# A metaformer of eight images on one core: preparation and feed-forward woven into other stages, 7 + 21 sampled tiles, all loops written out

## The chip, the core and the metric

One core of a Trainium2 chip runs the whole program. The metric is the time of one execution on the device in microseconds; the profile is of one further execution. PE is the matrix engine, DVE the vector engine, ACT the scalar engine, POOL the GpSimd engine, SP the engine that issues the plain transfers.

## The reference, cut to what matters

```python
# x: (8, 56, 56, 64); per image N = 3136 tokens of C = 64
x = x + mixer(ln_c(x))      # t = x W; sim = relu(xn xn^T)^2, 3136 x 3136; y = sim t
t = t + moe(ln_t(t))        # 16 experts of 128, all computed: w3(silu(w1 x) * (w2 x)),
                            # weighted by the top two of a softmax gate
x = x + deform_conv(ln_c(x))# 3x3: a small convolution gives 18 offsets and 9 masks a token;
                            # 9 taps, each a bilinear mean of 4 pixels; then 576 -> 64
t = t + ffn(ln_t(t))        # gelu, 64 -> 256 -> 64, kept for the 1567 tokens with the
                            # highest router weight, times that weight
```

## The kernel before, in words

An image is 28 tiles of 112 tokens (two image rows), or 7 chunks of 4 tiles (448 columns). Work on image k runs beside the deformable convolution of image k-1, whose tiles are called sampled tiles here.

*Sampled tile.* GpSimd gathers, for each of 9 taps, 112 rows of 4 pixels x 64 channels out of `corner_table` in HBM (`gather_tile`, nine indirect transfers) into one of two buffers `G`. DVE's `weigh` has five pieces: three products with `corner_w`, two sums; the last gives `value` and frees the buffer for the tile after the next. PE's `sample` has four stages (transposes and products) with ACT's `sample_evac` between them, and DVE's `sample_add` adds the result to `xB`.

*Order on each engine for an image k with back (k > 0) and next (k < 7):*

1. `mixer`: two halves of the columns. A half has 7 bodies, a body 8 steps. A step is two blocks of scores on PE (`sims`), relu on ACT, squares on DVE (steps 1, 2, 4, 5, 7) or ACT (0, 3, 6), and on PE `mix`, which sums into `Y0`, `Y1`. Every body carries one sampled tile: 14 tiles per mixer (`MIX`, `MIX_FIRST` give the steps). At a half's end PE's products with `w_mix` are added to the input on DVE (`x1`, line 510).
2. The norm before the MoE, the logits, and `gate` on DVE; the shares are transposed to `dT`.
3. `experts_chunk`, 7 chunks of 16 experts: PE `up`, `spread`, the down product, `collect`; ACT silu; DVE the hidden product (line 579) and the scaled one (575); at the end the addition to `x1` (591, 593). With back, each chunk carries two sampled tiles: 14.
4. After the MoE: the convolution's norm of image k, `ffn(k - 1)` on PE and ACT, the feed-forward's norm of `xB`, transposes, the offset convolution (126 products of 448 columns), `positions` and `corners` on DVE up to `geo_done` (line 639), the norm of image k+1 and its transposes into the three stacks of the mixer. `geo_done` and the table's eight writes release the gathers of image k.

After image 7 come `ffn(7)`, the 28 tiles of its convolution beside a search for the router's threshold, the last norm and feed-forward, and the outputs.

Images 1 to 6 are one `Fori` loop on every engine; inside it the mixer's bodies 2 to 5 of each half are a `Fori` over pairs, the chunks 0 to 5 another, GpSimd's tiles another. Addresses come from registers there. For each tile GpSimd copies the nine indices of a tile to `index_now` and makes two one-element additions (`step`, line 326).

## Time and profile before

| | |
|---|---|
| three runs | 5343.38, 5344.97, 5354.42 us (median 5344.97) |
| the profiled execution | 5344.59 us, its span 5342.8 us |
| granted PE clock, mean | 0.839 of full |
| PE, PE's weight loads | 3931.8 us (74%), 2154.5 us (40%), x23964 each |
| DVE, ACT, POOL | 3282.9 (61%), 2524.7 (47%), 2450.1 (46%) |
| chain that ended last | PE 37%, POOL 25%, issue 16%, DVE 11% |

A busy share is that of the whole span. "issue" in the chain is time in which an engine waited for nothing that the profile shows. The profile's own start is the first instruction.

### The profile page before, as it was taken

What the parts mean: (1) busy time and instruction counts of PE and PEld (TensorE: products, weight loads), DVE (VectorE), ACT (ScalarE), POOL (GpSimd) and SP (SyncE); (2) the same over time, 40 slices, a digit from 0 to 9 for tenths busy, and PEclk for the clock granted to TensorE, in tenths of its full rate; (3) what the DMA queues carried; (4) which work ended last, traced back from release to release, by engine and by line L of the source; (5) the groups of instructions that cost most, each with busy time, mean ns of one, the idle gap of its engine ahead of it and who ended that gap; (6) DMA issues with size and microseconds to landing.
All of it is one profiled execution on the core that took longest, in us unless ns stands there. A gap on an engine that the chain in (4) does not pass through costs nothing.

```text
span 5342.8 us, 75215 instructions
## 1 busy us (share of the span) xinstructions
PE 3931.8 (74%) x23964; PEld 2154.5 (40%) x23964; DVE 3282.9 (61%) x4487; ACT 2524.7 (47%) x4177; POOL 2450.1 (46%) x2694
## 2 busy tenths in 40 slices
PE   6887777878688786878688786877778786883222
PEld 3433444444334443444344453344434443342112
DVE  5455556665567556665577656675567655664554
ACT  5655554456445553456444564455544554451001
POOL 0000864447352763527553573526643473416780
PEclk9898888979799897989799897988899897985555
DMA  2001221122112221122211321122211321124261
GB/s 60 7 0 29 72 62 41 45 76 62 43 57 56 68 62 42 54 64 62 54 53 36 88 62 44 57 61 63 61 47 39 81 62 41 51 57 95 76 146 39
DMA packets 351180, 303.37 MB, mean 57 GB/s; under 512 B 281424, under 2 KB 285888, under 8 KB 350944
## 3 DMA queue, kind: packets, MB, share of 16 engines
q0 software_dynamic: 96768, 231.34, 14.8%
q1 hardware_dynamic: 254176, 68.98, 6.1%
q8 instruction: 137, 2.24, 0.2%
q14 instruction: 99, 0.81, 0.0%
HBM read 252.58 MB, written 47.60 MB: 56 GB/s over the span
## 4 chain that ended last, share of the span: by engine, by line
PE 37%; POOL 25%; issue 16%; DVE 11%; another core or an unknown queue 3%; ACT 3%; DVEq 3%; DMA 1%; POOLq 0%; ACTq 0%; SPq 0%
PE PS L1123 33%; POOL G L339 23%; PE PS L1275 3%; DVE work L579 1%; POOL pool_cell L326 1%; ACT work L1003 1%; DVE st L356 1%; PE PS L1162 1%; DVE small L575 1%; DVE small L522 1%; DVE tmp L424 1%; DVE xm L409 1%; POOL index_now L335 1%; DVE smallc L356 1%
## 5 line engine op out<-in xcount | busy, mean ns | idle before, releaser
L339 POOL DMA_INDIRECT G<-corner_table,index_now x2016 | 2296.9, 1139 | 619.6 <-issue 599.8
L326 POOL TENSOR_TENSOR pool_cell<-pool_cell 112x1 f32<-112x1 f32 x448 | 112.5, 251 | 2099.0 <-DVE value L393 978.3
L944 ACT ACTIVATE work<-PS 112x784 f32<-112x784 f32 x896 | 723.3, 822 | 655.6 <-PE PS L1123 302.3
L387 DVE TENSOR_TENSOR G<-G,corner_w 112x768 f32<-112x768 f32 x672 | 634.0, 952 | 477.5 <-DMA G<-corner_table,index_now 476.9
L1003 ACT ACTIVATE work<-PS,descale 128x448 f32<-128x448 f32 x896 | 566.5, 633 | 688.2 <-PE PS L1123 553.5
L579 DVE SCALAR_TENSOR_TENSOR work<-PS,descale,work 128x448 f32<-128x448 f32 x896 | 597.9, 681 | 423.0 <-ACT work L1003 280.2
L1123 PE MATMUL PS<-xn_hl,xn_hh 128*112 128x392 f16 x1792 | 646.2, 361 | 266.8 <-ACT work L944 192.1
L478 DVE TENSOR_TENSOR work<-work 112x784 f32<-112x784 f32 x560 | 540.9, 973 | 421.3 <-PE PS L1123 309.1
L1123 PE MATMUL PS<-work,xj 112*64 112x392 f32 x3584 | 744.7, 530 | 0.0
L1123 PE MATMUL PS<-xn_hl,xn_ll 128*112 128x392 f16 x1792 | 622.6, 347 | 0.0
L1123 PEld LDWEIGHTS PS<-xn_hl,xn_hh 128*112 (+1 forms) x1792 | 243.6, 136 | 625.1 <-issue 312.5
L1123 PE MATMUL PS<-work,w3s 128*64 128x448 f32 x1792 | 462.2, 595 | 32.3 <-DVE small L575 28.5
L1123 PE MATMUL PS<-xn_hl,w1h 128*128 (+1 forms) x896 | 334.5, 373 | 180.0 <-DVE work L579 121.8
L1123 PE MATMUL PS<-ident,split 112*128 112x112 f16 x1344 | 130.1, 268 | 314.1 <-DVE split L434 215.6
L1123 PEld LDWEIGHTS PS<-work,xj 112*64 112x64 f32 x3584 | 276.5, 145 | 207.7 <-issue 169.8
L1008 ACT ACTIVATE small<-PS 128x448 f32<-128x448 f32 x448 | 242.7, 542 | 247.6 <-PE PS L1123 213.0
L1123 PE MATMUL PS<-xn_hl,w1l 128*128 (+1 forms) x896 | 333.3, 372 | 0.0
L1123 PE MATMUL PS<-xn_hl,w2l 128*128 (+1 forms) x896 | 333.0, 372 | 0.0
L1123 PE MATMUL PS<-xn_hl,w2h 128*128 (+1 forms) x896 | 332.9, 372 | 0.0
L391 DVE TENSOR_TENSOR G<-G 112x1152 f32<-112x1152 f32 x224 | 305.0, 1362 | 20.1
L575 DVE TENSOR_TENSOR small<-PS,small 128x448 f32<-128x448 f32 x448 | 276.5, 617 | 61.5 <-PE PS L1123 35.7
L929 ACT ACTIVATE val_cm<-PS 128x448 f32<-128x448 f32 x224 | 121.0, 540 | 388.2 <-PE PS L1162 340.3
(234 smaller groups left out, 5593.4 us busy)
## 6 DMA issues: line engine op xcount, KB each, us to landing
G<-corner_table,index_now POOLq DMA_INDIRECT x2016
corner_table<-xln SPq DMA_DIRECT2D x64, 392.0 KB
xin<-x SPq DMA_DIRECT2D x8, 784.0 KB, 6.2
yw_scratch<-yw SPq DMA_DIRECT2D x8, 784.0 KB, 9.4
x_scratch<-xB SPq DMA_DIRECT2D x7, 784.0 KB, 8.1
corner_table<-G SPq DMA_DIRECT2D x4, 841.0 KB, 7.0
x<-x_scratch SPq DMA_DIRECT2D x4, 784.0 KB
split<-yw_scratch SPq DMA_DIRECT2D x4, 784.0 KB
```

What stands on the lines that cost most here:

```text
L326: GP.tensor_tensor(pool_cell[:, cell:cell + 1], pool_cell[:, 0:1], pool_cell[:, 0:1], ALU.add).then_inc(s["pool_step"], 1)
L339: GP.indirect_dma_start(G[0:TP, q, tap * 4 * C:(tap + 1) * 4 * C], None, table, bass.IndirectOffsetOnAxis(ap=index_now[:, q, tap:tap + 1], ...
L387: V.tensor_tensor(g, g, bc(w, 2, C), ALU.mult)
L391: V.tensor_tensor(g[:, :, 0:2, :], g[:, :, 0:2, :], g[:, :, 2:4, :], ALU.add)
L478: V.tensor_tensor(sq[:, u % 4], relu[:, u % 2], relu[:, u % 2], ALU.mult).then_inc(s["sq_dve"], 1)
L575: V.tensor_tensor(scaled_y[:, p % 2, :], Y0[:, 0:CW], share[:, p % 2, :], ALU.mult).then_inc(s["scaled_done"], 1)
L579: V.scalar_tensor_tensor(hid[:, e % 4, :], S[2 + e % 2][:, 0:CW], descale[:, MOE2:MOE2 + 1], silu[:, e % 2, :], ALU.mult, ALU.mult).then_i ...
L944: A.activation(relu[:, u % 2], PS[u % 2][0:TP, :, 0:IW], ACT.Relu).then_inc(s["relu_done"], 1)
L1003: A.activation(silu[:, e % 2, :], S[e % 2][:, 0:CW], ACT.Silu, scale=descale[:, MOE1:MOE1 + 1]).then_inc(s["silu_done"], 1)
L1008: A.activation(share[:, e // 2 % 2, :], Y1[:, 0:CW], ACT.Copy, scale=1.0 / XS).then_inc(s["share_ready"], 1)
L1123: return P.matmul(o, a, b, start=start, stop=stop, skip_group_check=True)
L1275: ins = P.matmul(D1[0:TP, t * 128:(t + 1) * 128], scaled_y[:, p % 2, t * TP:(t + 1) * TP], ident[:, :], start=p == 0 and t == 0, stop=p == ...
```

## The change

- *After the MoE* only the two centerings of the norms (`geo_center`, `ffn_center`), the last sampled tile and the stacks of the next image are left.
- *Norm of the next image*: in seven pieces, one at expert 14 of each chunk on DVE (`norm_piece`), with ACT's square at chunk 2, a square root (and two table loads) at chunk 3, casts at chunk 5.
- *Preparation* of the convolution and of the feed-forward (`prepare`) of image k-1: spread by a hand-written table over bodies 0 to 6 of image k's mixer, on DVE, ACT and PE, in banks `D0` and `D1`. `geo_done` is at body 6. For the last image it runs by itself.
- *`ffn(k - 1)`* stands on PE and ACT between the logits and the dispatch, while DVE runs `gate`; `ffn_weigh` is at expert 8 of chunk 0.
- *Sampled tiles*: 0 to 6 are weighed in bodies 7 to 13, sampled one body later; the MoE's chunks take three each (21: tiles 6 to 26, weighing 7 to 27), tile 27 follows the chunks.
- PE's first stage of a tile also waits for the addition of the tile before (`conv_added`).
- All `Fori` loops but ACT's in the closing part are written out; GpSimd gathers straight from `index`, without the copy and the two steps.
- SP writes the table and stores `xB` of image k-1 at the start of image k, before it loads image k+1. Each norm has its own semaphores.

```diff
-MIX_FIRST = dict(own=(1, 2, 3, 4, 4), sample=(5, 6, 7, 7), evac=(5, 6, 7), add=7, weigh=(5, 6, 7, 7, 7))
-MOE_SAMPLE, MOE_EVAC, MOE_ADD, MOE_WEIGH = (0, 2, 4, 6), (2, 4, 6), 7, (1, 3, 4, 5, 7)
+MIX_FIRST_WEIGH = (3, 4, 5, 6, 7)
+MOE_TILES, MOE_STRIDE = 3, 5
+MOE_SAMPLE, MOE_EVAC, MOE_WEIGH, MOE_ADD = (0, 2, 3, 4), (2, 3, 4), (0, 1, 2, 3, 4), 5
...
 # SP, image
+                if has_back:
+                    write_table(k - 1)
+                    store_x3(k - 1)
                 if has_next:
                     sp.wait_ge(s["x1_added"], 4 * (k + 1))
                     load_x(k + 1)
-                write_table(k)
...
 # GpSimd
-            with pool.Fori(0, B) as b:
+            for b in range(B):
                 pool.wait_ge(s["geo_done"], b + 1)
                 pool.wait_ge(s["table_written"], (b + 1) * 128)
...
+                for t in range(T):
+                    if t >= 2:
+                        pool.wait_ge(s["valued"], b * T + t - 1)
+                    for tap in range(TAPS):
+                        col = t * TAPS + tap
+                        GP.indirect_dma_start(G[0:TP, t % 2, tap * 4 * C:(tap + 1) * 4 * C], None, table,
+                                              bass.IndirectOffsetOnAxis(ap=index[:, col:col + 1], axis=0)).then_inc(gath[t % 2], 16)
...
 # DVE
+            def take_x2(f):
+                dve.wait_ge(s["x3_stored"], 16 * (f + 1))
+                V.tensor_copy(xB[:, :, :], x1[:, :, :])
...
+            def prepare(i, j, u):
+                if (j, u) == (0, 3):
+                    ln_var("g", i, tmp, 0, LNC_EPS)
+                if (j, u) == (0, 6):
+                    ln_var("f", i, split_f, 1, LNT_EPS)
+                if (j, u) == (1, 0):
+                    ln_scale("g", i, xln, 0)
+                if (j, u) == (1, 3):
+                    split_l("g", i, 0)
+                if (j, u) == (1, 6):
+                    ffn_scale(i)
+                if (j, u) == (2, 0):
+                    add_skip(i)
+                if (j, u) == (3, 0):
+                    split_l("f", i, 1)
+                if (j, u) == (3, 6):
+                    take_x2(i)
+                if (j, u) == (5, 0):
+                    positions_floor(i)
+                if (j, u) == (5, 3):
+                    positions_part()
+                if (j, u) == (5, 6):
+                    corners_index(i)
+                if (j, u) == (6, 0):
+                    corners_weights()
...
+                            if back and j < OWN:
+                                prepare(k - 1, j, u)
+                            if back and j > OWN and u == MIX["add"]:
+                                sample_add(k - 1, mixer_tile(j) - 1)
+                            for piece in range(5):
+                                if back and j >= OWN and (MIX_FIRST_WEIGH if j == OWN else MIX["weigh"])[piece] == u:
+                                    weigh(k - 1, mixer_tile(j), piece)
...
+                    for i in range(MOE_TILES if back else 0):
+                        for piece in range(5):
+                            if e == MOE_STRIDE * i + MOE_WEIGH[piece]:
+                                weigh(k - 1, moe_tile(c, i) + 1, piece)
+                    if back and c == 0 and e == 8:
+                        ffn_weigh(k - 1)
+                    if has_next and e == 14:
+                        norm_piece(k + 1, c)
...
 # PE
+                    if n > 1:
+                        pe.wait_ge(s["conv_added"], n - 1)
...
+                if back:
+                    ffn(k - 1, (s["sm_shift"], k + 1))
                 pe.wait_ge(s["disp_split"], k + 1)
...
+                for stage in range(4):
+                    if back:
+                        sample(k - 1, TILE_LAST, TILE_LAST % 2, stage)
+                    if has_next and stage < 3:
+                        stacks(k + 1, stage * NCH, (stage + 1) * NCH)
```

On ACT, `prepare` has the squares at body 0, two square roots there, the casts and the table's copy at body 1 and 2, seven evacuations of the padded image from body 1 to 2, the offsets at bodies 3 and 4, the masks at (4, 6), and the seven `xf` evacuations at bodies 5 and 6; on PE the transposes and the offset products stand beside them, the latter in parts of three taps at bodies 3 and 4.

## Rows read from the trace of the kernel before

**Rows 1.** Stretches: A:B, length, busy us (instructions) of PE, loads, DVE, ACT, POOL, clock, DMA, GB/s.
```profile
58.00:141.00 83.00, 82.32 (x449) 40.68 (x448) 34.86 (x36) 62.50 (x84) 0.00 (x0) 0.99 0.11 42
...
471.00:523.00 52.00, 22.35 (x252) 14.59 (x253) 35.30 (x42) 28.47 (x46) 0.00 (x0) 0.67 0.27 62
2372.00:2493.00 121.00, 101.61 (x571) 55.49 (x570) 72.61 (x82) 69.42 (x105) 97.32 (x103) 0.91 0.25 73
2495.00:2619.00 124.00, 102.36 (x589) 58.75 (x587) 69.10 (x79) 69.08 (x105) 80.90 (x81) 0.88 0.20 59
2619.00:2669.00 50.00, 17.85 (x149) 14.39 (x149) 26.41 (x38) 17.64 (x29) 9.85 (x12) 0.54 0.18 37
2669.00:2884.00 215.00, 187.34 (x1020) 87.46 (x1020) 151.69 (x228) 94.66 (x181) 112.34 (x132) 0.93 0.18 53
...
2914.00:2981.00 67.00, 43.14 (x468) 33.59 (x467) 51.76 (x57) 43.32 (x68) 5.80 (x9) 0.77 0.35 82
4497.00:4759.00 262.00, 219.09 (x1187) 102.98 (x1188) 174.15 (x261) 110.81 (x211) 102.36 (x132) 0.93 0.15 44
...
4808.00:5214.00 406.00, 124.88 (x657) 83.29 (x655) 202.12 (x321) 35.67 (x91) 306.73 (x336) 0.52 0.44 105
```

**Rows 2.** The instruction that ends `corners`, whole run: count, durations, first and last start.
```profile
L639 DVE MEMSET cnt<- x8: 68/68/68, 516.7 to 4808.0; 112x12 uint32 x8
```

**Rows 3.** Timeline: ends of chunks, image 0 (first two) and image 4 (start, us).
```profile
417.38 0.42 DVE L593 TENSOR_TENSOR x<-x,PS 112x256 f32 x1
444.51 0.42 DVE L593 TENSOR_TENSOR x<-x,PS 112x256 f32 x1
...
2701.53 0.42 DVE L593 TENSOR_TENSOR x<-x,PS 112x256 f32 x1
...
2883.73 0.42 DVE L593 TENSOR_TENSOR x<-x,PS 112x256 f32 x1
2913.24 0.42 DVE L593 TENSOR_TENSOR x<-x,PS 112x256 f32<-112x256 f32 x1
```

**Rows 4.** Timeline between image 4's halves; and the larger instruction queue's packets, MB, share.
```profile
2494.71 3.59 PE L1123 MATMUL PS<-w_mix,small 64*112 64x64 f32 x28 [0.64 <-ACT small L993]
...
2501.58 0.62 DVE L510 TENSOR_TENSOR x<-xin,PS 112x448 f32<-112x448 f32 x1 [10.10 <-remote]
2506.58 0.62 DVE L510 TENSOR_TENSOR x<-xin,PS 112x448 f32<-112x448 f32 x1 [4.38 <-remote]
...
q8 instruction: 137, 2.24, 0.2%
```

**Rows 5.** Timeline, one sampled tile in the second mixer half: ninth gather, first and last piece.
```profile
2568.90 0.93 POOL L339 DMA_INDIRECT G<-corner_table,index_now  x1 [0.30 <-issue]
...
2571.72 0.96 DVE L387 TENSOR_TENSOR G<-G,corner_w 112x768 f32<-112x768 f32 x1 [5.16 <-DMA G<-corner_table,index_now]
...
2584.24 0.76 DVE L393 TENSOR_TENSOR value<-G 112x576 f32<-112x576 f32 x1
```

**Rows 6.** GpSimd's gathers in 2495:2619, 2669:2884 and 4843:5210: busy, mean ns, idle before.
```profile
L339 POOL DMA_INDIRECT G<-corner_table,index_now x62 | 74.0, 1194 | 19.6 <-issue 18.9
...
L339 POOL DMA_INDIRECT G<-corner_table,index_now x99 | 106.6, 1077 | 29.8 <-issue 29.5
...
L339 POOL DMA_INDIRECT G<-corner_table,index_now x232 | 270.5, 1166 | 68.3 <-issue 64.7
```

**Rows 7.** The stacks' transposes (timeline), and two groups of the stretch 2914:2971.
```profile
2357.32 8.55 PE L1123 MATMUL PS<-ident,split 112*128 112x112 f16 x84 [8.94 <-DVE split L430]
...
L1123 PE MATMUL PS<-padded,offh 128*32 128x448 f16 x63 | 7.6, 424 | 2.8 <-ACT padded L1021 2.8
...
L356 DVE TENSOR_REDUCE st<-tmp 112x28 f32<-112x1792 f32 x2 | 4.0, 2012 | 0.0
```

**Rows 8.** Timeline: `ffn`'s first product on PE, and DVE's first read of its result.
```profile
2305.15 0.35 PE L1123 MATMUL PS<-xf,f1h 128*128 128x448 f16 x1
...
2324.90 0.31 DVE L651 TENSOR_SCALAR w_all<-PS,descale,brc 112x28 f32 x1 [0.50 <-PE PS L1123]
```

More of the change, by code:

```diff
@@ L978, in mixer @@
                     relu_step(g0, 0)
-                    def body(j, v, first, last):
-                        mixer_body(g0 + j * SPB, hn * BPH + j, hn, (k - 1, j + half * BPH) if back else None, first, last,
-                                   (1 - v, (j + 1) * JB), MIX_FIRST if first and half == 0 else MIX)
-                    for j in range(2):
-                        body(j, j, j == 0, False)
-                    with act.Fori(1, BPH // 2) as bb:
-                        for v in range(2):
-                            body(bb * 2 + v, v, False, False)
@@ L1003, in experts_chunk @@
                     A.activation(silu[:, e % 2, :], S[e % 2][:, 0:CW], ACT.Silu, scale=descale[:, MOE1:MOE1 + 1]).then_inc(s["silu_done"], 1)
-                    if tiles and e % 8 in MOE_EVAC:
-                        sample_evac(*tiles[e // 8], MOE_EVAC.index(e % 8))
+                    for i in range(MOE_TILES if back else 0):
+                        for stage in range(3):
+                            if e == MOE_STRIDE * i + MOE_EVAC[stage]:
+                                sample_evac(k - 1, moe_tile(c, i), stage)
                     if e % 2:
@@ L1040, in image @@
                     act.wait_ge(s["disp_tr"], k * NCH + c + 1)
-                    A.activation(dT[0:2 * E, c * CW:(c + 1) * CW], (D0, D1, Y0)[c % 3][0:2 * E, 0:CW], ACT.Copy).then_inc(s["disp_cm"], 1)
-                with act.Fori(0, NCH) as c:
-                    experts_chunk(k, c, [(k - 1, c * 2 + 14 + q) for q in range(2)] if back else None)
-                if back:
-                    ffn(k - 1, 0, FFN_CUT[0])
-                square(n0 + 1, tmp, xln)
-                if back:
-                    ffn(k - 1, FFN_CUT[0], FFN_CUT[1])
-                    square(n0 + 2, split_f, xm)
-                    ffn(k - 1, FFN_CUT[1])
@@ L1101, in _ @@
+                A.activation(table_cell[:, 2:3], table_cell[:, 0:1], ACT.Sqrt)
+                for stage in range(3):
+                    if back:
+                        sample_evac(k - 1, TILE_LAST, stage)
+                    if has_next:
+                        stacks(k + 1, stage * NCH, (stage + 1) * NCH)
+            square("n", 0, tmp, xm)
+            norm_std(0)
+            norm_cast(0, 0)
+            norm_cast(0, 1)
+            stacks(0, 0, 3 * NCH)
             act.wait_ge(s["w_loaded"], 16 * 17)
@@ L1102, in _ @@
             act.wait_ge(s["const_done"], 1)
-            image(0, False, True)
-            with act.Fori(1, B - 1) as k:
-                image(k, True, True)
-            image(B - 1, True, False)
+            for k in range(B):
+                image(k, k > 0, k + 1 < B)
+            for j in range(OWN):
+                for u in range(SPB):
+                    prepare(B - 1, j, u)
             ffn(B - 1)
@@ L1249, in mixer @@
                         sims(0, i0 + 4 * IW, 1)
+                    if back and not half:
+                        pe.wait_ge(s["f_cm"], k * NCH)
                     pe.wait_ge(s["z_ready"], k * 2 + half + 1)
@@ L1289, in experts_chunk @@
                         up(e + 2, c)
-                    if tiles and e % 8 in MOE_SAMPLE:
-                        sample(*tiles[e // 8], MOE_SAMPLE.index(e % 8))
+                    for i in range(MOE_TILES if back else 0):
+                        for stage in range(4):
+                            if e == MOE_STRIDE * i + MOE_SAMPLE[stage]:
+                                t = moe_tile(c, i)
+                                sample(k - 1, t, t % 2, stage)
                     if e % 2:
@@ L1313, in experts_chunk, with ffn @@
                     up(1, c + 1)
-            def ffn(f):
+            def ffn(f, taken=None):
                 def up(c):
@@ L1366, in image @@
                     ins.then_inc(s["disp_tr"], 1)
                 pe.wait_ge(s["disp_cm"], (k + 1) * NCH)
-                experts_chunk(k, 0, START, False)
-                def chunk(c, last):
-                    experts_chunk(k, c, [(k - 1, c * 2 + 14 + q, q) for q in range(2)] if back else None, last)
-                if back:
-                    with pe.Fori(0, NCH - 1) as c:
-                        chunk(c, False)
-                else:
-                    chunk(0, False)
-                    with pe.Fori(1, NCH - 1) as c:
-                        chunk(c, False)
@@ L1380, in image @@
[L1380 to L1396 removed]
+                up(0, 0)
@@ L1414, in _ @@
+            stacks(0, 0, 3 * NCH)
             pe.wait_ge(s["w_loaded"], 16 * 17)
             pe.wait_ge(s["const_done"], 1)
-            image(0, False, True)
-            with pe.Fori(1, B - 1) as k:
-                image(k, True, True)
-            image(B - 1, True, False)
+            for k in range(B):
+                image(k, k > 0, k + 1 < B)
             def count(n, columns):
```

986 lines of the change are left out of this document (513 added, 473 removed).

## The prediction

> **What bounds the kernel now.** I read the stretches of the profile first, then the timeline at their borders, then the lists of groups for GpSimd. One core does everything, so the span is the sum of its stages, and a stage is priced by whichever engine ends last in it. A busy share over the whole span (PE's 74%) is a mean over stages with different limits.
>
> The stages of image 4, one with back and next, are in [rows 1]: first mixer half 121 us, second 124, norm, logits and gate together 50, six MoE chunks 215, and 67 for what follows the seventh, which takes 29.5 [rows 3]; the MoE is 245 in all. Image 0 has no tiles to sample; its first mixer half takes 83 with PE busy for 82.3. One image takes (4808.0 - 516.7) / 7 = 613.0 us [rows 2].
>
> Three things are to be seen.
> First, the 67 us after the MoE are a serial stretch: PE 43.1 busy at a granted share of 0.77, DVE 51.8, and GpSimd has nothing to gather (5.8).
> Second, a chunk without tiles takes 27.1 us, the last chunk, with two tiles sampled but written outside the loop and with its gathers already in, takes 29.5, and the five looped ones between them take (2883.73 - 2701.53) / 5 = 36.4 [rows 3]. Two tiles therefore cost 2.4 us of PE, 3 at most if the loop takes something in image 0 too, and the looped chunks lose some 7 to something else. DVE shows what, at the end of a mixer half: PE's last product for `x1` is over at 2498.3 and DVE adds it at 2501.58 and 2506.58, each after an idle time that no engine ended [rows 4]. That is 8 us just behind the exit of a `Fori`. The larger instruction queue fetches 2.24 MB in 137 packets over the run [rows 4]; looped code is asked for again at its jumps.
> The Trainium skill (Runtime: NRT & Kernel Launch, Instruction fetch mechanics) says that sequential code is fetched ahead and a taken branch to a page that is not held makes the engine wait. It would book these 8 us to the loops and none to straight code; the sum below takes them from the rows.
> Third, gathers. A mixer body with a tile waits for them: the ninth gather ends at 2569.83, DVE idles 5.16 us for the DMA until 2571.72, and `value` begins 12.5 us later and takes 0.76 [rows 5]. In the MoE GpSimd is not the bound: it is busy 112.3 us of 215 [rows 1] and pauses 29.8 between gathers [rows 6].
>
> **Price of a gather.** A gather with its pause takes (74.0 + 18.9) / 62 = 1.50 us in the second mixer half, (106.6 + 29.5) / 99 = 1.37 in the MoE, and (270.5 + 64.7) / 232 = 1.44 in the closing part, where DVE weighs without pause for GpSimd [rows 6]. Nine make a tile: 13.5, 12.4 and 13.0. The MoE figure is a mean over gathers with and without a weighing beside them. Gathers are longer where DVE weighs.
> The Trainium skill (GPSIMD Engine Reference, Specifications) names a shared SBUF interface, contended by DVE instructions with two SBUF inputs; `weigh` is such an instruction. By it three weighings a chunk instead of two lengthen the gathers, which speaks against this change; the rows agree with 12.4 against 13.0 to 13.5.
>
> **The change, stage by stage, for an image with back and next.**
>
> *After the MoE, 67 us become 14.* The norm of the next image is now in the chunks; feed-forward, convolution preparation and the norm of `xB` are gone from here. Left are 84 transposes, 8.55 us in one row [rows 7], with ACT's evacuations beside them, one tile's sampling (1.2 to 1.5 on PE), a table load, and the first scores. DVE's two centerings are 4 passes of 2.02 [rows 7], some 9 us, and lie under that. The loop's own jump, part of the 67, goes.
>
> *First half, 121 us become 102.* Seven tiles leave it, so no gather is waited for; what stays is image 0's 83. PE gets the preparation: 28 and 28 transposes (2 x 2.8 by the row of 84), 126 offset products (7.6 us for one kind of 63 with the other kind laid into it, part of it at the low clock; I take 7), 8 small transposes (1): 13.6, and 83 + 13.6 = 96.6. DVE gets about 26 us: its 51.8 after the MoE [rows 1], less some 18 for the next image's norm and `yw`, less 8 for the centerings. DVE used 34.9 of 83 in image 0 [rows 1]. ACT gets some 18 (its 43.3, less 9 for the stacks, 9 for feed-forward, 7 for the norm) beside 62.5. Both have room in sum, but each is an in-order queue: squares stand behind a 2 us pass. A square is due on DVE with gaps of about 2 us on either side of the three that ACT does, and the passes stand in these gaps; I add 5 for misfits. Lower bound 97; upper 125, if DVE's 26 all show. Behind `take_x2` is a wait on a store that stands in SP's queue after eight table writes; DVE would be held with all squares behind it. That is 2.2 bodies (some 30 us) after the table writes start, so it is a near thing, and a part of the 5.
>
> *Second half, 124 us become 104.* Still seven tiles, so still a ring of two buffers: gather 13.5, landing 1.9, then 12.5 + 0.76 for the weighing [rows 5], 0.3 (a pause) to restart: 29 for two tiles, rounded to 14.3 a body. Gathers start at body 6, so the first two bodies do not wait: 13 + 13 + 5 x 14.3, 4 for the turn of the halves, 2 at the end. The small GpSimd steps per tile and the 8 us of DVE at the loop's exit go. (In 4843:5210, 367 us hold 232 / 9 = 25.8 tiles, 14.2 each, of which 13.0 are gathers [rows 6]; of the other 1.2 I book 0.7 to the steps, between 0 and 1.2.) Bounds 96 and 118.
>
> *Norm, logits and gate, 50 us become 58.* One loop exit less: -2. `ffn` now stands between logits and dispatch. It took from 2305.15 to 2324.90 with its norms beside it [rows 8], 19.8, and can begin its second half only behind the exponential (4 us after the logits); PE's granted share is 0.54 there [rows 1], so the first products run at 1.2 GHz. I take 25 us, of which DVE's gate covers 16 (the 21 us from the logits to the first hidden product, less 5 of dispatch); 1 for the order: +10. Bounds +4 and +15.
>
> *MoE, 245 us become 279.* PE: 27.1 + 3 x 1.2 to 1.5 = 31 to 32 a chunk. DVE: 151.7 busy in six chunks [rows 1] is 25.3; a third weighing adds 5 (three products of 0.96, one sum of 1.4, one of 0.76 [rows 5]), a norm piece 2: 32. GpSimd: three tiles. It loses its small steps, so a tile costs 9 gathers + 0.3, and with all five pieces of a weighing always inside one gather I take 13.1 + 0.3 = 13.4, between 12.4 + 0.3 and 13.5 + 0.3: 40 a chunk. So the bound moves to GpSimd. Tiles 7 and 8 are there when the MoE begins; 9 to 27 are 19 gathers: 9.5 (tile 7's weighing, 5 of 16 experts) + 19 x 13.4 + 15 (from the last tile's first piece at expert 10 to the end of the chunk) = 279. At 12.7 it is 266, at 13.8 it is 287. The wait for `conv_added` is new in PE's queue; the add stands right behind one hidden product, so under 1 us and covered by `up`.
>
> Sum, with 2 between the halves: 102 + 2 + 104 + 58 + 279 + 14 = 559, against 613: -54, six times -324. Image 0: 52 after its MoE [rows 1] become 14, +6 for norm pieces in a MoE without tiles: -32. Image 7: halves and norm as above (-41), gate +10, MoE 262 to 279 (+17): -14. Closing part [rows 1]: 28 tiles are paced by GpSimd, busy or pausing 335 of 367 us [rows 6]; 0.7 less per tile: -20. The program's start, the last image's preparation, which now has no mixer to hide in as it had none before, and the last norm I leave as they are. -324 - 32 - 14 - 20 = -390 on the profiled 5344.6 (span 5342.8 and 1.8 around it; the median of the three runs is 5345.0): **4955 us**.
>
> **Rivals.**
> *A, gathers stay at their MoE mean (12.4 + 0.3 or less).* MoE 262 and first half 97: -22 in each of seven images, some 4800. For it: 12.4 in rows 6; against: that mean holds gathers beside an idle or hid-only DVE. Chance 0.14.
> *B, the woven preparation shows.* The order in the queues makes it serial in part: first half 125, gate +15. +28 for seven images, 5150. For it: eight of DVE's passes take 2 us [rows 7], 1.4 steps each; against: PE's own 13.6 gives them room. Chance 0.2.
> *C, slower than before: the unrolled program is fetched too late.* With no loops each engine must fetch all of its code anew, in packets of 16 KB (2.24 MB / 137 [rows 4]), beside the gathers. If a packet costs its engine what DVE lost at the exit, 4 us, then 98 packets on the path undo the 390, and from there it is slower than before; with 125 it is 4955 + 500 = 5455. Against: image 0's 83 with 82.3 busy and the last chunk's 29.5. The Trainium skill (same section) counts 256 instructions to a page of 16 KiB, by which PE's 47,928 would be 187 pages, and says that their crossing is mostly hidden. Chance 0.05.
> *D, the stalls were not the loops'.* The 8 us at the end of each half stay: +16 in each of seven images, 5067; the chunks are at GpSimd's pace anyway. Against: image 0's halves. Chance 0.1.
> The forecast has 0.51.
>
> **Range and chances.** The forecast's own bounds, half of the stage bounds added: 4870 to 5050. To leave out no more than two in ten it takes in D, B's 5150 and A's 4800: 4800 to 5165. This kernel's measurement tells a change above 0.2%, 11 us. Slower needs C or B and the upper bound of every stage: 0.06. Within 0.2%: 0.01. Faster: 0.93.
>
> **What would show it.** Chunks of 38 to 41 us with GpSimd busy without waits for `value`, and DVE waiting for the gather's DMA at piece 0; next `relu` 13 to 16 us after the last chunk; a first half of 97 to 110 without gathers and a second of 100 to 110; logits to the first hidden product 30 us; no idle time on DVE behind `x1` that nothing ended. The prediction is wrong if the first half is over 120, if chunks are under 36 or over 43, or if waits of 4 us that nothing ended stand at even distances in an engine's queue.

## The result and the profile after

The change makes the kernel slower by 1.25%: 5422.45 us (median of 9 runs, 5410.74 to 5437.49) against 5352.18 for the kernel before (median of 10); the ratio is 1.0125, interval 1.0108 to 1.0143. The forecast was 4955 us. The profiled execution took 5411.36 us with a span of 5409.4, 66.6 us more than the span before.

Stretches of the changed kernel (columns as in [rows 1]): image 4's first half, second half, norm to dispatch, six chunks, the seventh, what follows the MoE; then the last image's preparation and the closing part. Each row has the bounds, the length, the busy us (instructions) of PE, its loads, DVE, ACT and GpSimd, PE's clock, the DMA share and GB/s.

```profile
2375.00:2474.00 99.00, 93.77 (x638) 47.44 (x636) 61.61 (x69) 79.19 (x111) 8.72 (x8) 1.00 0.20 49
2476.00:2591.00 115.00, 96.78 (x572) 55.42 (x572) 68.32 (x78) 68.13 (x103) 75.84 (x64) 0.91 0.22 64
2591.00:2656.00 65.00, 42.47 (x346) 36.25 (x345) 29.02 (x43) 28.27 (x43) 7.81 (x9) 0.63 0.14 30
2656.00:2946.00 290.00, 217.41 (x1125) 106.57 (x1122) 193.42 (x279) 104.14 (x205) 175.29 (x160) 0.85 0.23 66
2946.00:2988.00 42.00, 33.25 (x183) 16.97 (x183) 31.20 (x45) 16.95 (x34) 14.00 (x12) 0.86 0.12 35
2988.00:2999.00 11.00, 8.76 (x102) 6.51 (x100) 4.87 (x5) 10.25 (x25) 0.00 (x0) 0.91 0.01 1
4842.00:4897.00 55.00, 30.48 (x293) 19.40 (x294) 33.09 (x39) 29.05 (x43) 0.00 (x0) 0.72 0.32 74
4897.00:5283.00 386.00, 110.76 (x571) 71.52 (x569) 197.83 (x318) 30.18 (x82) 289.51 (x252) 0.51 0.47 110
```

Beside [rows 1]: the first half falls from 121 us to 99, the second from 124 to 115, the stretch after the MoE from 67 to 11, the closing part from 406 to 386. The MoE grows from 245 to 332, norm to dispatch from 50 to 65. The ends of image 4's chunks (start, duration), which answer to [rows 3], are 42.5 to 51.1 us apart:

```profile
2703.97 0.42 DVE L677 TENSOR_TENSOR x<-x,PS 112x256 f32<-112x256 f32 x1
2750.93 0.42 DVE L677 TENSOR_TENSOR x<-x,PS 112x256 f32<-112x256 f32 x1
2798.85 0.42 DVE L677 TENSOR_TENSOR x<-x,PS 112x256 f32<-112x256 f32 x1
...
2945.51 0.42 DVE L677 TENSOR_TENSOR x<-x,PS 112x256 f32<-112x256 f32 x1
2988.00 0.42 DVE L677 TENSOR_TENSOR x<-x,PS 112x256 f32<-112x256 f32 x1
```

No engine is full in them. GpSimd, the bound of the forecast, is busy 175 of 290 us and waits 124 for DVE to free a buffer; DVE waits only 26.6 for gathers (groups of 2656:2946: busy, mean ns, idle before):

```profile
L330 POOL DMA_INDIRECT G<-corner_table,index x160 | 175.6, 1097 | 169.5 <-DVE value L374 123.8 <-issue 45.6
```
```profile
L656 DVE SCALAR_TENSOR_TENSOR work<-PS,descale,work 128x448 f32<-128x448 f32 x97 | 65.8, 679 | 36.8 <-ACT work L1111 20.4 <-issue 16.2
L368 DVE TENSOR_TENSOR G<-G,corner_w 112x768 f32<-112x768 f32 x54 | 51.3, 950 | 26.6 <-DMA G<-corner_table,index 26.6
```

**Where in a chunk.** An average over the 42 chunks of images 1 to 6, from each hidden product on DVE to the next, says at which expert the time lies. A chunk takes 47.3 us. Most steps take 1.4 to 2.7, but the step of expert 10 takes 6.1, that of 13 takes 6.8, that of 14 takes 3.7, and from expert 15 to the next chunk it is 7.2. Two of them can be read in one stretch of the timeline, chunk 2 of image 4:

```profile
2770.56 0.21 DVE L379 TENSOR_TENSOR xB<-xB,PS 112x64 f32<-112x64 f32 x1
2775.41 0.96 DVE L368 TENSOR_TENSOR G<-G,corner_w 112x768 f32<-112x768 f32 x1 [4.64 <-DMA G<-corner_table,index]
...
2781.23 1.36 DVE L372 TENSOR_TENSOR G<-G 112x1152 f32<-112x1152 f32 x1
2786.77 0.68 DVE L656 SCALAR_TENSOR_TENSOR work<-PS,descale,work 128x448 f32<-128x448 f32 x1 [4.18 <-issue]
2787.54 0.76 DVE L374 TENSOR_TENSOR value<-G 112x576 f32<-112x576 f32 x1
2788.22 2.01 DVE L336 TENSOR_REDUCE st<-tmp 112x28 f32<-112x1792 f32 x1
```
```profile
2782.55 0.60 PE L1187 MATMUL PS<-val_cm,dcn 128*64 128x112 f32 x8
...
2783.66 0.35 PE L1187 MATMUL PS<-xn_hl,w2l 128*128 128x448 f16 x1
...
2784.93 0.93 POOL L330 DMA_INDIRECT G<-corner_table,index  x1 [0.30 <-issue]
2785.51 0.26 ACT L947 ACTIVATE val_cm<-PS 128x112 f32<-128x112 f32 x1 [6.14 <-remote]
...
2786.10 0.64 ACT L1111 ACTIVATE work<-PS,descale 128x448 f32<-128x448 f32 x1
```

At expert 10 DVE begins the third weighing and waits 4.64 us for the gathers; PE, whose next product hangs on DVE, stands as long. At expert 13 everything stands: ACT's copy L947 needs PE's product over `val_cm`, which ends at 2783.15, and starts at 2785.51, "remote", that is, a semaphore rose then and no instruction ends near it. The trace's records of the semaphores say more. The update for that product stands at 2785.49, 2.3 us behind it. That of the `up` product which ends at 2784.02 stands at 2787.68, and it comes with those of three later products, four updates within 0.14 us. The tile's ninth gather lands at 2787.35. In chunk 6, where no tile is left to gather, the same copy starts 0.05 us after the same product:

```profile
2977.03 0.60 PE L1187 MATMUL PS<-val_cm,dcn 128*64 128x112 f32 x8
...
2977.68 0.26 ACT L947 ACTIVATE val_cm<-PS 128x112 f32<-128x112 f32 x1 [3.91 <-PE PS L1187]
```

Counted over the six chunks 2656:2946, 22 of PE's 233 recorded updates stand more than 1 us behind the last product that makes them, and none of DVE's 153 and ACT's 158, which all stand 0.01 us behind. In image 0, without gathers, all 479 of PE's stand within 0.03 us. (The records have gaps where gathers run: 38 of PE's 271 updates, 38 of DVE's and 43 of ACT's are missing there, none in image 0.) So **PE's signals come late by some microseconds while gathers run: single ones in between, the others together, soon after a tile's last gather has landed**. The ends of PE's products are modelled by the profile, so it does not tell whether the signal waits or the product itself ends late; PE goes on to start later products before the late update, which speaks for the signal. At expert 14 the norm piece (L336, 2.01) follows.

The same is seen at the turn of the halves, where the forecast had expected nothing:

```profile
2476.17 2.93 PE L1187 MATMUL PS<-w_mix,small 64*112 64x64 f32 x28 [0.73 <-ACT small L1089]
...
2483.51 0.62 DVE L570 TENSOR_TENSOR x<-xin,PS 112x448 f32<-112x448 f32 x1 [11.07 <-remote]
...
2486.03 0.94 POOL L330 DMA_INDIRECT G<-corner_table,index  x1 [0.30 <-issue]
2489.93 0.62 DVE L570 TENSOR_TENSOR x<-xin,PS 112x448 f32<-112x448 f32 x1 [5.80 <-remote]
```

The products are over at 2479.1; the first addition is 4.4 us late, with gathers still being issued, the second 10.8, and 1.4 after the last of 18 gathers issued in a row has landed (2488.51). No loop is near: this is the stall of [rows 4] in a program without a loop there. The trace of before speaks against the loop too. From the first of the last four copies of z on ACT to the end of the second addition it takes 6.3 us at the end of image 0's first half, 7.0 in images 2 and 5, and 11.1 to 14.6 in the five others, behind the same `Fori` each time.

### The profile page after: what moved, and what is told of

Its sections match the earlier page's. It is cut to its first block, busy times and chain, and to the rows that moved or that the text cites. A ratio compares the mean times of both kernels' runs of the same rounds, so it can differ in the third digit from the quotient of the medians.

```text
span 5409.4 us, 63093 instructions
## 1 busy us (share of the span) xinstructions
PE 3985.1 (74%) x23992; PEld 2183.0 (40%) x23992; DVE 3267.8 (60%) x4497; ACT 2499.7 (46%) x4216; POOL 2263.5 (42%) x2021
## 3 DMA queue, kind: packets, MB, share of 16 engines
q0 software_dynamic: 96768, 231.34, 14.6%
## 4 chain that ended last, share of the span: by engine, by line
PE 35%; DVE 16%; POOL 15%; issue 12%; ACT 9%; another core or an unknown queue 5%; DMA 4%; DVEq 3%; SPq 0%; POOLq 0%; ACTq 0%
PE PS L1187 33%; POOL G L330 15%; DVE work L656 3%; DMA G<-corner_table,index 3%; DVEq L370 2%; PE PS L1399 2%; DVE G L372 2%; DVE G L368 2%; DVE value L374 2%; ACT work L1111 1%; ACT work L1048 1%; DVE small L652 1%; DVE st L336 1%; DVE work L559 1%
## 5 line engine op out<-in xcount | busy, mean ns | idle before, releaser
L330 POOL DMA_INDIRECT G<-corner_table,index x2016 | 2262.9, 1122 | 2973.8 <-DVE cnt L519 1339.3
L1187 PE MATMUL PS<-work,w3s 128*64 128x448 f32 x1792 | 528.3, 647 | 163.8 <-DVE small L652 153.0
L1187 PE MATMUL PS<-xn_hl,w1h 128*128 128x448 f16 x896 | 350.3, 391 | 323.2 <-DVE work L656 274.1
L1187 PEld LDWEIGHTS PS<-xn_hl,xn_hh 128*112 128x112 f16 x1792 | 237.0, 132 | 438.2 <-issue 196.2
L1187 PE MATMUL PS<-xn_hl,w1l 128*128 128x448 f16 x896 | 343.9, 384 | 0.0
L1187 PE MATMUL PS<-xn_hl,w2h 128*128 128x448 f16 x896 | 341.0, 381 | 0.0
L1187 PE MATMUL PS<-xn_hl,w2l 128*128 128x448 f16 x896 | 339.8, 379 | 0.0
L1187 PE MATMUL PS<-val_cm,dcn 128*64 128x112 f32 x2240 | 251.8, 299 | 116.5 <-ACT val_cm L947 64.5
L1399 PE MATMUL PS<-ident,small 128*112 128x128 f32 x1792 | 328.6, 316 | 0.6 <-DVE small L652 0.6
L1399 PEld LDWEIGHTS PS<-ident,small 128*112 128x112 f32 x1792 | 254.6, 155 | 105.5 <-issue 84.8
```

Source lines behind the costliest of these rows:

```text
L330: GP.indirect_dma_start(G[0:TP, t % 2, tap * 4 * C:(tap + 1) * 4 * C], None, table, bass.IndirectOffsetOnAxis(ap=index[:, col:col + 1], ax ...
L1187: return P.matmul(o, a, b, start=start, stop=stop, skip_group_check=True)
L1399: ins = P.matmul(D1[0:TP, t * 128:(t + 1) * 128], scaled_y[:, p % 2, t * TP:(t + 1) * TP], ident[:, :], start=p == 0 and t == 0, stop=p == ...
```

## The experiments

The kernel before took 5358 us (median) on the chip of experiments 1 to 4, 5351 on that of 5 to 8, 5280 on that of 9 to 12 and 5281 on that of 13 to 15, so times are compared as ratios to it on the same chip. Runs without a ratio are one execution each, to be read by stages.

**1. norm_end.** The norm piece moves from expert 14 to where DVE waits for the last collect.

```diff
-                    if has_next and e == 14:
-                        norm_piece(k + 1, c)
                 scale_pair(E // 2 - 1)
+                if has_next:
+                    norm_piece(k + 1, c)
```

> The changed kernel with the norm piece of each chunk moved from expert 14 to behind the last scaled product, where DVE idles about 3 us for the last collect. Theory N (a 2 us pass in the middle of the expert queue costs its own 2 us and the stall behind it, 4 us a chunk): the steps of experts 14 and 15 fall from 3.7 + 7.2 us to 1.6 + 6, a chunk from 47.3 to 43.5 to 44, and seven images give 7 x 7 x 3.5 = 170 us back: about 5250. Rival (DVE is the bound of the chunk, so a pass costs its own length wherever it stands): no more than 1 us a chunk, 5370. Rival G (GpSimd or the gathers pace the chunks): no change, 5420.

5300.1 us, ratio 0.9893 (0.9838 to 0.9949). Chunks take 44.6, 2.6 less. One cheap move is worth 2.3% against the changed kernel and makes it faster than the kernel before. DVE in chunk 4 of image 4: last scaled product, piece, addition to `x1`:

```profile
2820.51 0.62 DVE L652 TENSOR_TENSOR small<-PS,small 128x448 f32<-128x448 f32 x1 [1.23 <-PE PS L1187]
2821.23 2.03 DVE L436 TENSOR_TENSOR tmp<-xm,st 112x1792 f32<-112x1792 f32 x1
2824.05 0.42 DVE L675 TENSOR_TENSOR x<-x,PS 112x256 f32<-112x256 f32 x1 [0.80 <-PE PS L1399]
```

The wait before the addition was 3.06 us in chunk 2 of the changed kernel and is 0.80: the piece fills it. Theory N holds, at 2.6 of its 3.5.

**2. two_tiles.** The third tile of a chunk is left out, with the counts of the semaphores adjusted.

```diff
-MOE_TILES, MOE_STRIDE = 3, 5
+MOE_TILES, MOE_STRIDE = 2, 5
```

> The changed kernel with the third sampled tile of each chunk left out (the tiles at experts 0 and 5 stay, experts 10 to 15 have none): 21 of 28 tiles of the images 0 to 6 are sampled, so seven tiles an image are not computed. Theory of the prediction (GpSimd paces the chunk, 13.4 us a tile): 27 to 32 us a chunk, the PE bound. Theory W (the third window costs its wait for the gathers, 4.5 us at expert 10, its weighing, some 5, and the late signals of PE at expert 13, 5): 47.3 - 15 = 32 to 34 us a chunk, with the norm piece's 4 still in it. Rival (a chunk with two tiles costs what the looped one did): 36 to 40.

Chunks of 37.5: the third window costs 9.8 us. With two tiles and the norm piece, a chunk without any loop takes about what the looped one of [rows 3] took (36.4). The forecast's 27 to 32 falls, and W's 34 too: expert 13 still takes 3.5 and the chunk's end 7.8, so a part of the late signals stays.

**3. one_tap.** One gather of nine (and DVE's wait for so many), DVE's and PE's work unchanged.

```diff
-                    for tap in range(TAPS):
+                    for tap in range(TAPS if t < 2 else 1):
```

> The changed kernel with all nine gathers for the first two tiles of an image and only the first of the nine for each further tile; DVE's weighings, PE and ACT are unchanged and read old pixels, so the convolution's values are not those of the reference. Theory P (PE's signals reach ACT and DVE several us late while gathers run: the updates of the semaphores that PE's products count stand 2 to 5 us behind the products and come together when the ninth gather has landed): the 6.8 us step of expert 13 falls to 2.0, the wait of 4.5 at expert 10 goes, the 4 to 10 us between PE's last product of a mixer half and the addition to x1 go; a chunk takes 37 to 39 us. Rival F (these stalls are late instruction fetches of the written-out program): the step of expert 13 stays near 6.8 and x1 stays late; a chunk takes 42 to 43. Rival D (DVE is the bound with three tiles): 42 or more with DVE busy throughout.

Chunks of 37.9: expert 10 takes 1.6 us, expert 13 takes 2.6. The MoE of image 4 with DVE 223 of 266 us busy:

```profile
2434.00:2700.00 266.00, 229.54 (x1311) 117.01 (x1309) 223.35 (x323) 120.97 (x239) 20.89 (x19) 0.91 0.04 12
```

Theory P is met in its size: the gathers cost 9.3 us a chunk, 4.5 at expert 10 and 4.2 at 13. Rival F falls: code and its fetches are the same. In the first mixer half, where tiles 0 and 1 are still gathered in full, `x1` is as late as before.

**4. before_unrolled.** The kernel before, all loops but those of the closing part written out.

```diff
-            with dve.Fori(1, B - 1) as k:
+            for k in range(1, B - 1):
...
-                with dve.Fori(0, NCH - 1) as c:
+                for c in range(0, NCH - 1):
```

> The kernel before with all loops but those of the closing part written out, nothing else changed. The prediction's theory (a looped chunk loses 7 us to the jump, a mixer half 8 us at its exit): chunks of 29.5, x1 on time, and 7 x (6 x 7 + 16) = 400 us less: about 4950. Theory P (these stalls are the gathers' and not the loops'): chunks stay at 35 to 36.5, x1 stays 8 us late, and the time falls only by the jumps themselves, 0 to 60 us: 5290 to 5350. Rival F (the written-out program is fetched too late): slower than 5345.

5204.2 us, ratio 0.9711 (0.9657 to 0.9766). An image takes 596 us in place of 612: 11 of the 16 in the halves, 2 in the MoE, 3 after it; image 7, whose MoE was looped too, gains 29. But the chunks stay (34.8 on average against 35.1), and the stall at `x1` stays:

```profile
2433.49 2.96 PE L1123 MATMUL PS<-w_mix,small 64*112 64x64 f32 x28 [0.64 <-ACT small L993]
2436.79 0.62 DVE L510 TENSOR_TENSOR x<-xin,PS 112x448 f32<-112x448 f32 x1 [6.46 <-PE PS L1123]
2443.91 0.62 DVE L510 TENSOR_TENSOR x<-xin,PS 112x448 f32<-112x448 f32 x1 [6.50 <-remote]
```

In the first halves of all seven images with tiles it takes 11.7 to 14.5 us from the first of the last four copies of z to the end of the second addition, against 5.7 in image 0. So the loops did cost something, 154 us of the 400 that the expectation took from the forecast, in other places than it said; P's bound of 60 was too low. The larger instruction queue fetches 3.05 MB here against 2.24 in [rows 4], and no loss from it is seen.

**5. spread.** norm_end with the weighings at experts 0 to 4, 6 to 10, 11 to 15.

```diff
-MOE_TILES, MOE_STRIDE = 3, 5
+MOE_TILES, MOE_STRIDE, MOE_START = 3, 5, (0, 6, 11)
...
-                            if e == MOE_STRIDE * i + MOE_WEIGH[piece]:
+                            if e == MOE_START[i] + piece:
```

> norm_end with the three weighings of a chunk at experts 0 to 4, 6 to 10 and 11 to 15 in place of 0 to 4, 5 to 9 and 10 to 14. The gathers for the third begin when the first frees its buffer and take some 15 us to land; at expert 10 DVE waits 4.5 us for them. Theory R (ring of two buffers, wait at the third window): one expert more between them takes 1.5 to 2 us off that wait, and the next tile's gathers start later by as much; 0.5 to 2 us less a chunk than norm_end's 44.6, and 5210 to 5275 in all. Theory P (PE's late signals while a tile's last gathers run) says that the 4 to 5 us at expert 13 move to another expert but stay, unless no hand-over of PE stands there. Rival (GpSimd's pace bounds the chunk): no change, 5300.

5263.1 us, ratio 0.9846 (0.9797 to 0.9894). DVE's wait for gathers in the MoE falls from 31 to 10 us an image (mean of images 1 to 6), the 6.6 us of expert 13 to 3.0; experts 3, 5 to 7, 9 and 11 grow by 0.7 to 1.7 each, and a chunk takes 44.1, only 0.6 less. The late signals move, as P says.

**6. unrolled_direct.** before_unrolled with GpSimd gathering from `index`, without its copy and steps.

```diff
-                step(1 + q)
-                GP.tensor_copy(index_now[:, q, :], index[:, bass.ds((u * 2 + q) * TAPS, TAPS)]).then_inc(s["pool_step"], 1)
-                pool.wait_ge(s["pool_step"], n + 2)
-                step(3 + q)
```

> before_unrolled with GpSimd gathering straight from the index tile, without its copy and its two one-element additions per tile, as the changed kernel does; the order of the stages and the 14 + 14 tiles are those of before. The prediction's price: 0.7 us a tile where tiles pace the work: 20 in the closing part, 5 to 9 in each of seven images where the mixer's bodies wait for gathers: 5110 to 5160. Rival (the steps lie under the weighing): 20 in the closing part alone, 5185. Rival (more gathers beside the work mean more late signals): 5200 or more.

5249.3 us, ratio 0.9807 (0.9753 to 0.9861): not faster than before_unrolled (0.9711), rather slower; their intervals touch, and they ran on two chips. By its trace what follows the last image's MoE is 8 us shorter and an image 11 longer (607 against 596), chunks 36.0 against 34.8. A GpSimd that gathers sooner gained nothing where it stands beside the MoE. Why the chunks lengthen is not settled.

**7. hold_gathers.** The changed kernel; tile 1 is gathered only after both additions to `x1`.

```diff
                         pool.wait_ge(s["valued"], b * T + t - 1)
+                    if t == 1 and b < B - 1:
+                        pool.wait_ge(s["x1_added"], 4 * (b + 1) + 2)
```

> The changed kernel with one wait more on GpSimd: the gathers for tile 1 of an image start only when both additions to x1 of the first mixer half are done. Nothing in that half needs them. Theory P (gathers hold PE's signals back): from the last copy of z to the end of the second x1 addition 16.6 us become 6.3, as in image 0, and this half is 8 to 10 us shorter in seven images; the first bodies of the second half then wait for tile 1, and give 0 to 8 of it back. Rival F (late instruction fetch at the turn of the halves) and rival Q (PE's products there are slow by themselves): 14 to 17 us remain.

5341.5 us in one run, and the additions follow PE at once (image 4):

```profile
2447.29 2.93 PE L1189 MATMUL PS<-w_mix,small 64*112 64x64 f32 x28 [0.73 <-ACT small L1091]
2448.88 0.62 DVE L572 TENSOR_TENSOR x<-xin,PS 112x448 f32<-112x448 f32 x1 [5.33 <-PE PS L1189]
2450.26 0.62 DVE L572 TENSOR_TENSOR x<-xin,PS 112x448 f32<-112x448 f32 x1 [0.76 <-PE PS L1189]
```

From the first of the last four copies of z to the end of the second addition 16.5 us become 5.7. From there to the second half's z it is 102.7 us, and 100.7 in the changed kernel, so 2 of the 10.8 are given back. A wait added to GpSimd takes 70 us off the span, in this one execution. F and Q fall, and this is the cleanest sign that the gathers make the signals late: code, products and additions are the same.

**8. before_one_tap.** The kernel before with its loops, and one gather of nine.

> The kernel before, loops and all, with nine gathers for the first two tiles of an image and one for each further tile; the convolution's values are not those of the reference. Theory P: the chunks in the loop fall from 36.4 to 30 to 31 although they are looped, the x1 additions of both halves come within 4 us of PE's products, and mixer halves with seven tiles take 105 to 110. The prediction's theory (7 us a chunk and 8 a half are the loops'): chunks fall at most to 34, x1 stays 8 us late.

Looped chunks of image 4, 30.5 us apart:

```profile
2420.16 0.42 DVE L593 TENSOR_TENSOR x<-x,PS 112x256 f32 x1
2450.66 0.42 DVE L593 TENSOR_TENSOR x<-x,PS 112x256 f32 x1
2481.15 0.42 DVE L593 TENSOR_TENSOR x<-x,PS 112x256 f32 x1
```

That settles the reading of [rows 3]: with jumps and all, a looped chunk takes 1 us more than the last one's 29.5, and it weighs one tile more than that. The 5.9 us between 30.5 and 36.4 are the gathers'; in the kernel before, 38 of PE's 227 recorded updates in 2669:2884 are over 1 us late. `x1` is added 1.6 us after PE's products begin.

**9. half_bytes.** The same nine indirect gathers with 512 bytes a row; and **10. plain_gather**, nine plain transfers by GpSimd with the same bytes as the original.

```diff
+                            GP.indirect_dma_start(G[0:TP, t % 2, tap * 4 * C:tap * 4 * C + 2 * C], None,
+                                                  table.rearrange("r (two c) -> (r two) c", two=2),
+                                                  bass.IndirectOffsetOnAxis(ap=index[:, col:col + 1], axis=0)).then_inc(gath[t % 2], 16)
```
```diff
+                            GP.dma_start(G[0:TP, t % 2, tap * 4 * C:(tap + 1) * 4 * C], table[t * TP:(t + 1) * TP, :]).then_inc(gath[t % 2], 16)
```

> The changed kernel with 512 bytes a row gathered in place of 1,024, for all tiles but the first two of an image (the same nine indirect transfers, half the bytes, other pixels: the convolution's values are not those of the reference). It asks what of a gather holds PE's signals back. If the bytes on the way do, the step of expert 13 falls from 6.8 us to 2.5 to 5 and the wait at expert 10 from 4.5 to 3 or less; if it is GpSimd's issue of indirect transfers, whatever their size, both stay within 0.5 us and the chunk at 46 to 47.3.

> The changed kernel with nine plain transfers of 112 consecutive rows of 1,024 bytes, issued by GpSimd, in place of the nine indirect ones, for all tiles but the first two of an image (the same bytes, no indices: the convolution's values are not those of the reference). If GpSimd's work on indices holds PE's signals back or sets the 13 us of a tile, expert 13 falls to 2 to 3 us and the wait at expert 10 goes: chunks of 38 to 40 us, like one_tap. If a transfer of scattered or plain rows is the same load to the signals, expert 13 stays at 5 to 7.

Image 4's MoE in half_bytes (329 us, 33 GB/s) and GpSimd's group there, then both for plain_gather (267 us, 77 GB/s):

```profile
2649.00:2978.00 329.00, 246.64 (x1313) 120.95 (x1312) 225.44 (x323) 121.28 (x241) 188.71 (x171) 0.87 0.13 33
```
```profile
L334 POOL DMA_INDIRECT G<-corner_table,index x171 | 188.7, 1104 | 174.9 <-DVE value L379 125.4 <-issue 49.5
```
```profile
2417.00:2684.00 267.00, 231.27 (x1312) 117.72 (x1310) 223.42 (x323) 121.34 (x240) 88.30 (x171) 0.91 0.27 77
```
```profile
L334 POOL DMA_DIRECT2D G<-corner_table x171 | 88.3, 524 | 215.0 <-DVE value L377 212.0 <-issue 2.9
```

Half the bytes change nearly nothing: 1104 ns an issue, expert 13 at 6.3 us, chunks of 46.7. The full bytes without indices change all: 524 ns an issue, expert 13 at 2.6, chunks of 38.0, as if there were hardly a gather. The packets are the same in kind in both kernels, pairs of 4,096 and 3,072 bytes. By the records of the semaphores none of PE's 314 updates in this MoE is over 0.3 us late, against 24 of 283 in half_bytes. The only updates over 0.3 us late between image 1's first half and image 7's MoE stand at the seven turns of the halves, where tiles 0 and 1 are still gathered by index: up to 9.9 us. It is the indirect issue by GpSimd, not the data on the way, that makes PE's signals late and the third window wait. Whether the indices do it or the longer time that GpSimd takes to issue was not separated.

**11. end_hold** (norm_end and the held gather) and **12. spread_hold** (spread and the held gather).

> norm_end and hold_gathers together. The two savings lie in different stages and should add: 5422 - 120 - 70 = 5230, between 5215 and 5250. Rival (the held gathers move every later tile, and the chunks lock to other late signals): 5260 or more.

> spread and hold_gathers together. If they add: 5263 - 70 = 5193, between 5175 and 5215, which is below before_unrolled's 5204 or equal to it. Rival as for end_hold: 5230 or more.

end_hold: 5213.3 us, ratio 0.9863 (0.9809 to 0.9917); spread_hold: 5157.9, ratio 0.9736 (0.9676 to 0.9796). Both ran on the chip where the kernel before takes 5280, so the expected times do not bear on them. spread_hold gains 1.1% over spread, near the 1.3% expected, with intervals that only just part. end_hold gains 0.3% over norm_end where 1.3% was expected; with intervals of 0.5% either way and two chips this is inconclusive. In its trace the turn is as short as in hold_gathers.

**13. two_holds** (tile 8 is held too, for the second half's `x1`), **14. gate_weigh** (tile 7 is weighed between the norm and the logits), and **15. before_unrolled_b**, on one chip.

```diff
-                    if t == 1 and b < B - 1:
-                        pool.wait_ge(s["x1_added"], 4 * (b + 1) + 2)
+                    if t in (1, 8) and b < B - 1:
+                        pool.wait_ge(s["x1_added"], 4 * (b + 1) + (2 if t == 1 else 4))
...
                 split_l("a", k, 0)
+                for piece in range(5 if back else 0):
+                    weigh(k - 1, BPH, piece)
                 gate(k)
```

> spread_hold with a second held gather: those for tile 8 of an image start only when the additions to x1 of the second half are done. They are needed in the MoE, 65 us later. If gathers issued by GpSimd hold PE's signals back there as well, the second half's x1 comes 3 us earlier in seven images: 20 us less, a ratio to before of 0.969 to 0.971. Rival (tile 8 comes late and the MoE starts later): no gain or a loss, 0.973 or more.

> two_holds with the weighing of tile 7 moved out of chunk 0 into DVE's idle time of 7.8 us between the norm before the MoE and the logits, so that its five pieces (5 us) cost nothing there, and the gathers for tile 9 start some 20 us earlier. A window in a chunk costs about 5 us of DVE's time at the least (two_tiles: 10 for a window with its sampling): 5 to 8 us less in each of seven images, 35 to 55 in all: a ratio to before of 0.959 to 0.963. Rival (the gathers for tile 9 now run beside logits and feed-forward and hold PE's signals there): a gain under 20, 0.966 or more.

> before_unrolled once more, on the chip of the two others. A ratio of 0.968 to 0.974 as before; then the woven order of two_holds and gate_weigh ends level with it or below it. If it ends below both, the whole weaving is worth nothing beside the loops.

two_holds: 5127.4 us, ratio 0.9707 (0.9675 to 0.9739). gate_weigh: 5128.8, 0.9712 (0.9676 to 0.9748). before_unrolled_b: 5138.2, 0.9728 (0.9703 to 0.9752). two_holds has the lowest ratio of all, 0.9707 / 1.0125 = 4.1% under that of the changed kernel, with the same work in nearly the same places; from the written-out loops alone (before_unrolled_b) it cannot be told, so the weaving by itself is not shown to be worth anything. Its second half ends, from the first of the last four copies of z to `x1`, in 7.5 us where spread_hold took 10.3 (image 4); in time the gain over spread_hold, 0.3%, lies inside the intervals. gate_weigh gains nothing, as its rival said: chunk 0 falls from 39.4 to 36.0 us and chunk 1 rises from 42.8 to 47.3; the late signals meet another place.

## Why the prediction was wrong

For image 4 the forecast's sum is 559 us against 613 before; measured from first `relu` to first `relu` it is 624. By its own steps, counted between instructions (so a figure can differ by 1 us from the stretches above):

- *First half, 102*: 99. Right. The preparation hides in PE's and DVE's gaps; rival B falls here.
- *Second half with the turn, 106*: 117. The bodies are right: with the turn's stall gone it is 108 (hold_gathers). The step that failed is "the 8 us of DVE at the loop's exit go". Rival D had this at this place, though it named no cause. What the forecast held against it, image 0's halves, speaks for it: they have the same loop, and no stall.
- *Norm to dispatch, 58*: 64. The term for `ffn` in the gate was +10; from the end of the dispatch weights to the first hidden product it takes 16 in place of 4, so +12; 2 more lie between z and `x1` (8.4 against 6.3, from the first of the last four copies). Inside its bounds.
- *After the MoE, 14*: 11. Right.
- *Closing part, -20*: -20. Right in sum; experiment 6 says nothing against it there.
- *MoE, 279*: 333, and this decides. The failed step is "two tiles cost 2.4 us of PE and the looped chunks lose some 7 to something else", the loop. The 7 were mostly the gathers beside the chunk (experiment 8: 5.9), so each chunk kept them and the third tile added its own. The 2.4 were read from a chunk that weighs one tile; with two weighed, and no gathers to speak of, it is 30.5 - 27.1 = 3.4. Three things make up the 47.3 us. Without gathers a chunk with three tiles is 37.9 (one_tap), where plain sums had given 32 for DVE: the hidden product, the weighing and PE's `up` wait for one another in order. The norm piece, booked at its own 2 us under GpSimd's pace, costs up to 4: image 0's chunks, with pieces and no tiles, take 28.6 to 33.7 us against 27.1 in [rows 3]; 2.6 of it is given back by a better place. The gathers add 9.3, 4.5 as a wait for the ring of two buffers at the third window and 4.2 at expert 13 as late signals of PE.
- *GpSimd as the bound*: it did not become it. A gather with its pause took (175.6 + 45.6) / 160 = 1.38 us, 12.4 a tile, rival A's price; three tiles are 37 us of 47. Rival A was right on the price (its MoE of 262 is 266 by the forecast's own sum at 12.7), and it bought nothing, as DVE frees the buffers too late. Gathers do get longer beside a weighing, 1.7 us at 2766.98 against 0.93 with DVE idle; by the Trainium skill's rule of a shared SBUF interface (GPSIMD Engine Reference, Specifications) that is so, and the trace agrees in direction, but the mean of 1097 ns is hardly above the 1077 of [rows 6].
- *Rival C*, the one that ended slower, said late instruction fetches. It falls: one_tap and plain_gather have the same code on PE and ACT and no such stall in the chunks, and before_unrolled is faster than its looped form. The Trainium skill (Runtime: NRT & Kernel Launch, Instruction fetch mechanics) has waits at taken branches; by that rule writing out the loops gives something, and the ratio of 0.9711 agrees, with 16 us an image and none of it behind `x1`; that these are waits for a fetch is not shown. The time came out slower by a mechanism that no rival named.
- The wait for `conv_added` was not tried by itself; in image 4's chunks no idle time of PE ends with it.
- The sign for "wrong" was well placed: chunks over 43, and they took 47.3. That for the loops, "waits of 4 us that nothing ended", came, at the same expert of each chunk rather than at even distances in a queue.

In sum, on the profiled spans: six images at +68, image 0 at -12, image 7 at +27, the rest at -16: +67.

## What to carry to other kernels

A stall that "nothing ended" behind PE is not yet the loop's or the fetch's. Look at what runs beside it, and at whether the same stall is there in a stage without that neighbour: image 0 had the loops and no gathers, and no 8 us. Before work is woven into a stage, price it by the place in the in-order queue where it lands, not by its length: the same 2 us pass cost 2.6 us a chunk less where DVE waited anyway. And where GpSimd issues indirect gathers, hold those that nobody needs yet away from places where DVE or ACT wait for PE; one wait more gave 1.3% in a single run, 1.1% between spread and spread_hold, and nothing clear between norm_end and end_hold.

## What the runs showed of the hardware

- While GpSimd issues indirect gathers, semaphore updates of PE come late, and none recorded of DVE or ACT does: by up to 5.3 us in the six chunks, by up to 10.8 behind 18 gathers in a row. Those behind a tile's last gather arrive together, four within 0.14 us at 2787.68. 512 or 1,024 bytes a row make no difference; plain transfers of the same bytes do not do it in the chunks (0 of 314 updates).
- It is not every gather: in the closing part, with GpSimd gathering without a stop, ACT's copy starts 0.05 us after PE's product (5052.45) and one of 105 recorded updates is over 0.3 us late (by 4.3), and in the second mixer half of image 4, behind the turn, only two are over 1 us late, together (1.7 and 1.6). What else it takes was not found.
- GpSimd takes 524 ns to issue a plain transfer of 112 rows of 1,024 bytes, and 1.10 us for an indirect one of either size.
- PE's granted share in the six chunks fell from 0.93 to 0.85: behind the wait of 4.56 us at expert 10 the `up` products of 448 columns take 0.58 us in place of 0.35 (2777.37), behind the stall of expert 13 the next still takes 0.36 and those from 2795.39 on, behind the norm piece, 0.58.
- The kernel before is 1.3% faster on two of the four chips of the experiments (5280 and 5281 us) than on the two others (5351 and 5358).
